# The reciprocals of a pair's softmax sums: one exponential of 128x256, and four products on VectorE

## The edit

`rcp` becomes 128x256, laid out as `logs` is, so that one ScalarE instruction fills it in place of four of 64 partitions each. The regrouping of halves of partitions, from (half of the rows, head) to (head) and columns, moves into VectorE's product: four products of 64 partitions by 256 columns, two of which read `rcp` at another base partition than `oo`, in place of one of 128x512. Semaphores and the order of the steps stay as they are.

```diff
-        rcp = sb("rcp", [128, 512], F32)
+        rcp = sb("rcp", [128, 256], F32)
...
-                for r0 in (0, 64):
-                    for q0 in (0, 64):
-                        m = act.activation(out=rcp[r0:r0 + 64, 4 * q0:4 * q0 + 256], in_=logs[q0:q0 + 64, :],
-                                           func=AF.Exp, scale=-1.0)
-                m.then_inc(sems["RC"], 1)
+                act.activation(out=rcp[:, :], in_=logs[:, :], func=AF.Exp, scale=-1.0).then_inc(sems["RC"], 1)
...
-                dve.tensor_tensor(out=ofm[t % 2][:, 512 * p:512 * (p + 1)], in0=oo[:, :], in1=rcp[:, :], op=ALU.mult
-                                  ).then_inc(sems["NM"], 1)
+                for r0 in (0, 64):
+                    for q0 in (0, 64):
+                        m = dve.tensor_tensor(out=ofm[t % 2][r0:r0 + 64, 512 * p + 4 * q0:512 * p + 4 * q0 + 256],
+                                              in0=oo[r0:r0 + 64, 4 * q0:4 * q0 + 256], in1=rcp[q0:q0 + 64, :], op=ALU.mult)
+                m.then_inc(sems["NM"], 1)
```

## What the kernel has to compute

```python
xn = _layernorm(x)                                   # x: (32, 2048, 1024) f32
qkv = einsum('bse,fe->bsf', xn, w_in)                # 16 heads of 64, windows of 512 rows
scores = einsum('bhnqd,bhnkd->bhnqk', qb, k2) * scale + slopes * delta   # each window sees itself and the one before
p = softmax(where(valid, scores, -inf))
out = einsum('bhnqk,bhnkd->bhnqd', p, v2)
attn = einsum('bse,fe->bsf', o, w_out)
x_q = clip(round(xn / x_scale), -128, 127)           # one x_scale for each row
ffn = (x_q @ weight_q.T) * x_scale * weight_scale + bias
result = x + attn + ffn
```

## The kernel as it stood

| | before |
|---|---|
| times of three runs, us | 1566.13, 1791.06, 1801.06 |
| profiled execution: its time, and the span of its slowest core, us | 1567.68, 1566.1 |
| spans of the 8 cores in it, us | 1558.3 to 1566.1 |
| granted TensorE clock in it | 0.998 to 0.999 |
| TensorE matmul busy, us (share of the span) | 1503.8 (96%) |
| VectorE busy | 870.3 (56%) |
| ScalarE busy | 1100.7 (70%) |
| GpSimd busy | 828.9 (53%) |

### Its profile

One profiled execution on the slowest core, in us unless ns is written; L12 is line 12 of the kernel. 1 busy time (PEld: TensorE's weight loads), 2 busy tenths in 40 slices (PEclk: granted clock), 3 DMA queues, 4 the chain that ended last, 5 costly groups with the idle time before them and its releaser, 6 DMA issues.

```text
span 1566.1 us, 38406 instructions; the slowest of 8 cores (1558.3 to 1566.1 us)
## 1 busy us (share of the span) xinstructions
PE 1503.8 (96%) x12653; PEld 713.0 (46%) x12844; DVE 870.3 (56%) x1592; ACT 1100.7 (70%) x2382; POOL 828.9 (53%) x1234
## 2 busy tenths in 40 slices
PE   6899999999999999999999999999999999999998
PEld 3344444444444444444444444444444444444443
DVE  4646546465564745647466464654647456474364
ACT  5667777777557787777755777777775677777772
POOL 5337645456464645546457454564546555565263
PEclk9999999999999999999999999999999999999999
DMA  9997645535465353543745345353453735436332
GB/s 184 199 208 179 172 110 143 146 109 142 129 152 145 98 167 104 140 141 98 168 130 154 115 137 149 109 143 111 142 146 109 183 102 143 136 100 185 93 88 71
DMA packets 208889, 214.56 MB, mean 137 GB/s; under 512 B 139820, under 2 KB 140332, under 8 KB 208184
## 3 DMA queue, kind: packets, MB, share of 16 engines
q1 hardware_dynamic: 203512, 197.41, 46.3%
q0 software_dynamic: 5184, 14.68, 5.5%
HBM read 153.32 MB, written 37.75 MB: 122 GB/s over the span
## 4 chain that ended last, share of the span: by engine, by line
PE 87%; DVE 4%; issue 4%; POOL 2%; DMA 1%; SPq 1%; ACT 1%; DVEq 0%; POOLq 0%; ACTq 0%
PE dn L586 64%; PE oo L628 8%; PE sc L551 6%; PE de L619 5%; PE sc L536 4%; DVE p L829 1%; SPq L1120 1%; DMA xnfm<-xn 1%; DVE u L788 1%; POOL xres L1002 1%; DVE ofm L811 0%; DVE small L849 0%; DVE small L851 0%; POOL u L924 0%; ACT p L670 0%
## 5 line engine op out<-in xcount | busy, mean ns | idle before, releaser
L670 ACT ACTIVATE p<-sc,kbias_sb 128x256 bf16<-128x256 f32 (+3 forms) x1392 | 604.3, 522 | 262.9 <-PE sc L551 260.7
L586 PE MATMUL dn<-xnfm,wqk 128*128 128x512 bf16 x1855 | 434.6, 379 | 12.5 <-issue 7.3
L829 DVE TENSOR_TENSOR p<-p,tri_sb 128x512 bf16<-128x512 bf16 (+1 forms) x608 | 276.6, 455 | 119.4 <-ACT p L682 114.2
L924 POOL TENSOR_TENSOR u<-u,xres 128x256 f32<-128x256 f32 x240 | 170.1, 729 | 286.3 <-DVE u L803 286.3
L586 PEld LDWEIGHTS dn<-xnfm,wqk 128*128 128x128 bf16 x1920 | 178.4, 98 | 231.5 <-issue 33.5
L586 PE MATMUL dn<-wout_sb,ofm 128*128 128x512 bf16 x957 | 230.5, 380 | 16.8 <-issue 7.2
L586 PE MATMUL dn<-wv_sb,xnfm 128*128 128x512 bf16 x986 | 236.4, 379 | 4.9 <-issue 3.0
L586 PE MATMUL dn<-wq_sb,xqfm 128*128 128x512 bf16 x944 | 226.1, 379 | 2.0 <-DVE q L760 1.2
L716 ACT ACTIVATE rcp<-logs 64x256 f32<-64x256 f32 x512 | 212.3, 415 | 16.2
L760 DVE CAST k<-dn 128x512 bf16<-128x512 f32 x96 | 66.4, 691 | 218.6 <-PE dn L586 218.5
L682 ACT ACTIVATE p<-sc 128x1024 bf16<-128x1024 f32 (+3 forms) x152 | 145.5, 960 | 50.5 <-PE sc L536 50.3
(11 more groups left out here) (81 smaller groups left out, 1446.6 us busy)
## 6 DMA issues: line engine op xcount, KB each, us to landing
wqk<-w2bf SPq DMA_DIRECT2D x224, 256.0 KB, 3.2
xres<-x SPq DMA_DIRECT2D x64, 512.0 KB, 4.9
xpre<-x SPq DMA_DIRECT2D x62, 512.0 KB, 4.4
out<-u SPq DMA_DIRECT2D x124, 256.0 KB, 2.3
wqk<-w POOLq DMA_DIRECT2D x16, 256.0 KB, 7.7
w2bf<-wqk SPq DMA_DIRECT2D x16, 256.0 KB, 6.9
wq_sb<-w POOLq DMA_DIRECT2D x8, 256.0 KB, 11.7
wv_sb<-wv POOLq DMA_DIRECT2D x2, 1024.0 KB, 17.2
```

The lines of the kernel that those rows point to most:

```text
L586: m = pe.matmul(out=dn[g % 2][:, :], lhsT=lhs, rhs=rhs, start=(k == 0), stop=(k == 7))
L670: m = act.activation(out=pbuf[b % NPB][:, 512 * hp + c0:512 * hp + c1], in_=sc[b % 2][:, 512 * hp + c0:512 * hp + c1], func=AF.Exp, bias=k ...
L829: dve.tensor_tensor(out=pt, in0=pt, in1=m, op=ALU.mult).then_inc(sems["MK"], 1)
L924: pool.tensor_tensor(out=u[:, 256 * q:256 * q + 256], in0=u[:, 256 * q:256 * q + 256], in1=buf[:, 512 * half + 256 * q:512 * half + 256 * ...
```

## Expected

The prediction took TensorE to bound the kernel, its matmuls busy for 1503.8 of 1566.1 us. It summed 1566 - 3 (exponentials) + 8 (late copies) = 1571 us, range 1560 to 1592 us.

## Measured

Run time went up by 1.5%.

The changed kernel takes 1.0148 times the time of the kernel before, 95% interval 1.0137 to 1.0159: about 23 us more. Its quickest five of six runs lie between 1588.16 and 1589.36 us, those of the kernel before at 1566.13, 1567.21 and 1568.63 us; runs in which the cores of a die had a lower clock are left out of the ratio. The profiled execution took 1589.35 us, with spans of 1582.1 to 1587.7 us and granted clocks of 0.996 to 0.999. The slowdown is clear, but under 2%.

A forecast was written before the change was run, and what follows sets the result against it.

The forecast's parts named there:

- a mechanism that was right: On VectorE: a copy behind the longer product frees a dense PSUM bank too late for TensorE; 8 us in the sum.
- ScalarE gives back some 3 us: On ScalarE: three of four exponentials go, 159 us of busy time, of which perhaps 3 us come back.
- The price of a product: On VectorE: four products at 420 ns replace one of 681 ns, 1.0 us more for a pair, 128 us in all.
- Which pairs pay: In each tile, a reduction follows the product in only two of eight pairs, 32 times in all; these pay.
- The 2 us that other pairs might add: In pairs without a reduction behind their product: late copies may add 2 us.
- What they pay: At the 32 products with a reduction behind them: 0.2 us each, 6 us, from one stretch with 1.1 us margin.
- The other side: VectorE late through whole slots: each of 128 products costs TensorE 0.3 us, 1604 us; slower by over 2% had chance 0.12.

## Looking back

### Why the prediction was wrong

What was measured is a slowdown of about 23 us (1.0148); a cost of 5 us was forecast, by a mechanism that was right and with a size that was not. The time lies within 2% and inside the range of 1560 to 1592 us, but that is owed to the width of the range and not to the sum. The main cause: four products of 64x256 hold VectorE for 1.75 us where one of 128x512 held it for 0.60, and in two of the eight pairs of each tile a copy of a dense PSUM bank that TensorE waits for stands behind them in a queue without idle time. With four products in the other six pairs alone the kernel took 1.0033 times the time of before; with four products everywhere and ScalarE's four exponentials kept, 1.0126.

- **ScalarE gives back some 3 us: right.** With the single exponential alone the kernel took 0.9974 of the time of before, 4 us less (1562.79 us in the profiled execution), though with the change 168 us of ScalarE's busy time went. ScalarE was not what TensorE waited for: 6.2 us of waits for its exponentials were there to be won.
- **The price of a product: too low by 0.15 us.** 4 x 420 - 681 ns = 1.0 us more for a product was worked out from durations. That each of the four lasts 420 ns was right (419 measured), but consecutive instructions overlap: the one product had its successor start 0.08 us before its end (0.60 against 0.68 us), the four follow one another with none. What counts is start to start, and it rose by 1.15 us.
- **Which pairs pay: right.** It was forecast that only the pairs with a long reduction behind their product pay, two of the eight, and the waits that were added in tiles 2 to 14 are in these two alone. The 2 us that other pairs might add were not found there.
- **What they pay: the step that failed.** The term was 0.2 us for each of 32 products, 6 us in all, or 3.2 us over the 16 tiles for each of the two places in a tile. It was taken from a single stretch (the product of the second pair, in slot 2 of a tile's slots 0 to 7), in which the copy ended 1.1 us ahead of TensorE's need. Measured from the dense group that is copied to the one that needs its bank, that place cost 5.9 us in tiles 2 to 14 and the other one, behind the fourth pair's product in slot 4, 15.0 us (core 1 before, core 3 after; some 2.6 us came back elsewhere in these tiles). Two things were missed in the stretch that was read. The need was put at the matmul's start, while a matmul starts 0.147 us after the end of the copy that it waits for (median of the waits after); and behind the longer product the copy came 1.31 us later, from 2.30 to 3.61 us after the start of the dense group that it copies, here before and after:

```profile
711.59 1.90 PE L586 MATMUL dn<-xnfm,wqk 128*128 128x512 bf16 x8
...
713.89 0.68 DVE L760 CAST q<-dn 128x512 bf16<-128x512 f32 x1
```

```profile
718.40 1.90 PE L586 MATMUL dn<-xnfm,wqk 128*128 128x512 bf16 x8
...
722.01 0.69 DVE L756 CAST q<-dn 128x512 bf16<-128x512 f32 x1
...
722.85 1.46 PE L586 MATMUL dn<-wout_sb,ofm 128*128 128x512 bf16 x6 [0.28 <-DVE q L756]
```

So TensorE waits there for 0.28 us in most tiles. The other place, in slot 4, was not priced by rows of its own, and it had no margin: TensorE waited behind it already, some 0.5 us in ten of 13 tiles. These are most of the 12 waits for `u`, 7.4 us in all, that the profile of before shows; the forecast used them for its rival alone. Where a wait exists, added time goes through nearly whole: 1.10 of 1.15 us in the tile that was read. By the groups' starts tiles 2 to 14 became 18.3 us longer.

- **The end was not in the sum.** The last tile became 3.4 us and the stretch behind it 3.6 us longer. In the last tile TensorE's wait behind the fourth pair's product rose from 1.15 to 2.77 us, and on the core that was measured the granted clock behind it was 0.50 for 3.4 us; on two cores without that the last tile became only 2.1 us longer. In the stretch behind it the product of the last pair has nothing to hide behind: TensorE's wait for it rose from 1.7 to 2.7 us, one for a mask behind the product before it from 0.5 to 1.4, and a lower clock came on top (below).
- **The other side** that was named, late copies at all 128 products, 1604 us, did not come: VectorE, at 64% busy, empties its queue between the pairs. Taking the 1.9 us of small instructions for the scales out of the full stretch, with VectorE's work unchanged, brought the changed kernel to 1.0062, and the 0.92 us wait that ended there to zero in all 13 tiles; moving the two reductions one step earlier, with all work kept, brought it only to 1.0089: the wait behind the second pair's product went in ten of 13 tiles, but behind the fourth pair's, where nothing left the full stretch, the 0.92 us wait became longer (1.28).

### What to carry to other kernels

Price an instruction that is split by start-to-start times of such instructions, not by durations, and look for each place where the longer piece stands in a full queue ahead of something that the critical engine waits for: a place where that engine waits already passes the whole increase on, a place with a margin passes on what exceeds it, all others nothing. One place that is read does not stand for the others, a wait that the profile of before already shows is the first to look up, and the last iteration is a place of its own (here it and the end behind it cost 7 of 23 us). If such a place is to be relieved, take work out of the stretch in which the queue is never empty; another order within it left it as long here (7.66 us) and only moved the wait.

### What the runs showed of the hardware

Instructions of VectorE that start at another base partition (the first partition that an operand lies on, here 0 or 64) than the one ahead of them did not overlap with it. In the kernel with four products at common base partitions, the median time from one start to the next was 331 ns from the first to the second and 348 from the third to the fourth, under the duration of some 406 to 428 ns, but 420 where the base changes between them; with the change, where every product reads `rcp` at another base than the one before, it is 419, 429 and 441, never less than the duration. These two steps, 88 and 93 ns, are nearly all of the 0.20 us between the 1.55 and the 1.75 us. The Trainium skill, "VectorE: DVE Perf Modes", section "Two Vector instructions with no wait between them", says that an instruction is held until all earlier ones have finished when an input starts in another quadrant (a group of 32 partitions) than the first input that the last instruction to read that memory took from it, or its output in another than the last written. By that rule three of the four products and the mask behind them are held with the change, and only the third product and the mask with common bases; the trace agrees, as the starts of 419, 429 and 441 ns and the single one of 420 show.

At the end, TensorE stood idle for 2.7 us before the last output products and then ran at about half its clock, 1.2 of 2.4 GHz, for 3.4 us; before, the idle time was 1.7 us and the clock stayed whole. Busy time of each engine by stretch, after (core 2; us, instructions; then granted clock, DMA share, GB/s) and before (core 4):

```profile
1568.90:1572.30 3.40, 3.40 (x9) 1.27 (x10) 0.00 (x0) 0.00 (x0) 0.00 (x0) 0.53 0.00 0
```

```profile
1548.70:1552.00 3.30, 3.23 (x15) 1.50 (x16) 0.69 (x1) 0.00 (x0) 0.77 (x2) 1.00 0.00 0
```

9 matmuls in 3.4 us against 15 in 3.3; from the first of the last output groups to the second it took 1.64 us longer on core 3 (3.37 against 1.72). That is nearly half of the 3.6 us that the end lost. The same happened in the last tile behind the wait of 2.77 us, on core 3 but not on cores 2 and 7 (TensorE alone, core 3):

```profile
1520.00:1523.40 3.40, 2.80 (x7) 0.50 0.39 77
```

Such an idle time did not always bring the lower clock: with four products in six pairs TensorE stood idle for 2.55 us ahead of the last output products on each of the six cores whose matmuls were all recorded, and the clock fell on three of them and stayed whole on three. What decides it stays open.

VectorE and GpSimd seem to slow one another when they run at the same time. In the kernel with four products in six pairs, a mask and an instruction of GpSimd start within 0.03 us of each other on both of these cores: on core 0 the mask takes 0.41 us and GpSimd's 0.90, on core 3 the mask 0.86 and GpSimd's 0.62. The small product for the scales takes 0.15 and 0.68 us. The timeline of core 0, then of core 3:

```profile
732.18 0.90 POOL L997 TENSOR_SCALAR xq<-xqt 128x512 bf16<-128x512 f32 x1 [0.22 <-POOL xqt L992]
732.19 0.41 DVE L836 TENSOR_TENSOR p<-p,tri_sb 128x512 bf16<-128x512 bf16 x1
...
734.87 0.15 DVE L856 TENSOR_TENSOR small<-small 128x4 f32<-128x4 f32 x1
```

```profile
736.12 0.62 POOL L997 TENSOR_SCALAR xq<-xqt 128x512 bf16<-128x512 f32 x1 [0.22 <-POOL xqt L992]
736.15 0.86 DVE L836 TENSOR_TENSOR p<-p,tri_sb 128x512 bf16<-128x512 bf16 x1
...
739.29 0.68 DVE L856 TENSOR_TENSOR small<-small 128x4 f32<-128x4 f32 x1
```

The third step's wait goes with it: core 0 waits at it in one of the 13 tiles (span 1559.6 us), core 3 in ten, 0.8 us and more (1567.5), and on both cores the small product took 0.68 us in each tile with that wait and 0.15 in each without. That these slower instructions cause the wait is argued from the order of the queue; what puts a core on one side was not taken apart, and no run moved GpSimd's instruction.
